# Gated two-layer block: routing weights spread by DMA through DRAM, second product of a pair on GpSimd, fp32 down projection, four PSUM banks for gate and up

### Which function is being tuned?

```python
x = x + tanh(g_xattn[0]) * L0_xattn(layernorm(x), ctx)   # A: 8 experts, top 2
x = x + tanh(g_ffn[0])   * L0_ffn(layernorm(x))          # B: below
x = x + tanh(g_xattn[1]) * L1_xattn(layernorm(x), ctx)   # C: attention, 16 heads
x = x + tanh(g_ffn[1])   * L1_ffn(layernorm(x))          # D: ternary weights, gelu

# B
combine = 2.5 * normalised sigmoid scores of the 8 chosen experts, 0 elsewhere
g = silu(einsum('th,eih->tei', h, w_gate))
u = einsum('th,eih->tei', h, w_up)
routed = einsum('tei,ehi->th', g * u * combine[:, :, None], w_down)
shared = silu(h @ sh_gate.T) * (h @ sh_up.T) @ sh_down.T
out = routed + shared
```

### What does the change do?

The routing weights of a chunk are copied to SBUF in fp32, stored to DRAM (64 KB), and for each pair read back with each row repeated over 64 partitions (256 KB in SBUF), into a ring of four buffers. The product with them moves from VectorE, which read them in PSUM, to GpSimd, which reads both operands in SBUF. Its fp32 result goes to the down projection as it is: four fp32 matmuls with fp32 weights replace twelve fp16 ones, and the split into halves is gone from ScalarE and GpSimd. The PSUM bank of the spread weights joins gate and up, which now have two sets of two banks. The fp32 down weights are loaded as they are, by two DMAs in sub-layer A, where before they were split into halves. A few pieces of C move by one or two steps.

```diff
+    RING = 4
-        wdn = sb("wdn", [P, 2, NP * P], F16)
+        wdn = sb("wdn", [P, NP * P], F32)
-        b_cT = sb("b_cT", [P, 2, CT], F16)
+        b_cT = sb("b_cT", [E32, CT], F32)
-        b_su = sb("b_su", [P, 2, CT], F32)
-        b_act = sb("b_act", [P, 2, CT], F32)
-        b_ah = sb("b_ah", [P, LAG + 1, CT], F16)
-        b_al = sb("b_al", [P, LAG + 1, CT], F16)
+        b_su = sb("b_su", [P, RING, CT], F32)
+        b_act = sb("b_act", [P, RING, CT], F32)
...
-        GU, SPREAD = (ps4[:, 2, :], ps4[:, 0, :], ps4[:, 3, :]), ps4[:, 1, :]
+        GU = ps4[:, 2:4, :], ps4[:, 0:2, :]
...
# SyncE
+            def store_comb(c):
+                sp.wait_ge(b_cT_ready, c + 1)
+                sp.dma_start(comb_rows[c % 2, :, :], b_cT[:, :]).then_inc(comb_stored, 16)
+                sp.wait_ge(comb_stored, 16 * (c + 1))
+
+            def load_spread(c, e):
+                q = PAIRS * c + e
+                at_least(sp, b_act_ready, q + 1 - RING)
+                src = comb_rows[c % 2, 2 * e:2 * e + 2, :].unsqueeze(1).to_broadcast([2, SEQ, CT])
+                sp.dma_start(b_sp[:, q % RING, :], src).then_inc(b_sp_loaded[q % RING], 16)
...
# GpSimd
-            def low_part(c, e):
-                n = NP * c + e
-                pool.wait_ge(b_ah_ready, n + 1)
-                at_least(pool, b_down_done, n - LAG)
-                pool.tensor_tensor(b_al[:, n % (LAG + 1), :], b_act[:, n % 2, :], b_ah[:, n % (LAG + 1), :],
-                                   ALU.subtract).then_inc(b_al_ready, 1)
+            def weigh_pair(c, e):
+                n, q = NP * c + e, PAIRS * c + e
+                pool.wait_ge(b_u_used, n + 1)
+                pool.wait_ge(b_sp_loaded[q % RING], 16 * (q // RING + 1))
+                at_least(pool, b_down_done, n + 1 - RING)
+                pool.tensor_tensor(b_act[:, n % RING, :], b_su[:, q % RING, :], b_sp[:, q % RING, :], ALU.mult)\
+                    .then_inc(b_act_ready, 1)
...
# ScalarE
-            def act_hi(c, e):
...
-                act.activation(b_ah[:, n % (LAG + 1), :], b_act[:, n % 2, :], ACT.Copy).then_inc(b_ah_ready, 1)
...
# VectorE, pair
-                    TT(b_su[:, n % 2, :], u_bank(n), b_silu[:, n % 2, :], ALU.mult).then_inc(b_u_used, 1)
-                    dve.wait_ge(b_u_used, n + 1)
-                    dve.wait_ge(b_spread_ready, PAIRS * c + e + 1)
-                    at_least(dve, b_al_ready, n - 1)
-                    TT(b_act[:, n % 2, :], SPREAD, b_su[:, n % 2, :], ALU.mult).then_inc(b_act_ready, 1)
+                    at_least(dve, b_act_ready, q + 1 - RING)
+                    TT(b_su[:, q % RING, :], u_bank(n), b_silu[:, n % 2, :], ALU.mult).then_inc(b_u_used, 1)
...
# TensorE, gate_up
                     at_least(pe, b_u_used, n)
-                    if c >= 2:
-                        pe.wait_ge(c_pT_copied, BP * (c - 2) + 2)
-                else:
-                    at_least(pe, b_u_used, n - 1)
+                if e < 2 and c >= 2:
+                    pe.wait_ge(c_pT_copied, BP * (c - 2) + 2 + e)
+                if e >= 2:
+                    pe.wait_ge(b_silu_ready, n - 1)
                 split_mm(g_bank(n), wpart(wgu_g, e), x).then_inc(b_g_ready, 1)
-                at_least(pe, b_silu_ready, n)
-                if e == 0 and c >= 2:
-                    pe.wait_ge(c_pT_copied, BP * (c - 2) + 3)
+                if e >= 2:
+                    pe.wait_ge(b_u_used, n - 1)
                 split_mm(u_bank(n), wpart(wgu_u, e), x).then_inc(b_up_ready, 1)
-
-            def spread(c, e):
...
-                pe.matmul(SPREAD, w, b_cT[:, c % 2, :], start=True, stop=True).then_inc(b_spread_ready, 1)
# TensorE, down
-                    last = split_mm(ps_out[:, t], (b_ah[:, n % (LAG + 1), t], b_al[:, n % (LAG + 1), t]),
-                                    wpart(wdn, e), start=(e == 0 and j == 0), stop=(e == NP - 1), shared=True)
+                    last = pe.matmul(ps_out[:, t], b_act[:, n % RING, t], wdn[:, e * P:(e + 1) * P],
+                                     start=(e == 0 and j == 0), stop=(e == NP - 1), skip_group_check=True)
```

More of the change, by code:

```diff
@@ L149, in build_flamingo @@
         tg = sb("tg", [P, 4], F32)
-        tgs = sb("tgs", [P, 4], F32)
         ident = sb("ident", [P, P], F32)
@@ L159, in build_flamingo @@
         headmask = sb("headmask", [P, 4], F32)
-        sel = sb("sel", [P, PAIRS, 2, SEQ], F16)
         half_pow = sb("half_pow", [P, NT], F32)
@@ L281, in build_flamingo @@
         b_combT_ready = sem("b_combT_ready")
-        b_ch_ready = sem("b_ch_ready")
-        b_cl_ready = sem("b_cl_ready")
+        b_cT_ready = sem("b_cT_ready")
+        comb_stored = sem("comb_stored")
+        b_sp_loaded = [sem(f"b_sp_loaded{n}") for n in range(RING)]
+        wdn_loaded = sem("wdn_loaded")
         b_g_ready = sem("b_g_ready")
         b_up_ready = sem("b_up_ready")
-        b_spread_ready = sem("b_spread_ready")
         b_silu_ready = sem("b_silu_ready")
@@ L289, in build_flamingo @@
         b_act_ready = sem("b_act_ready")
-        b_ah_ready = sem("b_ah_ready")
-        b_al_ready = sem("b_al_ready")
+        b_shared_ready = sem("b_shared_ready")
         b_down_done = sem("b_down_done")
@@ L364, in build_flamingo @@
         a_scan0, a_scan1, a_pos, a_tmp = (scratch(b_act, n) for n in range(4))
-        a_m16 = b_ah[:, 0, 0:NT * E8].rearrange("p (t e) -> p t e", e=E8)
+        a_m16f = b_act[:, 3, :].bitcast(F16)[:, 0:NT * E8]
+        a_m16 = a_m16f.rearrange("p (t e) -> p t e", e=E8)
         a_xn = [b_silu[:, n, :].rearrange("p (j d) -> p j d", d=P) for n in range(2)]
@@ L368, in build_flamingo @@
         b_stage = [cbuf[:, n * H // 2:(n + 1) * H // 2] for n in range(2)]
-        spare = b_al[:, :, :].rearrange("p a t -> p (a t)")
+        spare = b_act[:, 2, :].bitcast(F16)
         iota_i, iota_col = spare[:, 0:2 * P].bitcast(I32), spare[:, 2 * P:4 * P].bitcast(F32)
@@ L373, in build_flamingo @@
         iota_rep = wgu_g[:, :, :].rearrange("p a n -> p (a n)")[:, 0:P * NT].rearrange("p (b j) -> p b j", j=NT)
-        place_in = [w[:, :, :].rearrange("p a n -> p (a n)")[:, 0:P * NT].rearrange("p (b j) -> p b j", j=NT)
-                    for w in (wgu_u, wdn)]
+        place_in = [w[:, 0:P * NT].rearrange("p (b j) -> p b j", j=NT)
+                    for w in (wgu_u[:, :, :].rearrange("p a n -> p (a n)"), wdn[:, :].bitcast(F16))]
         block_of = [cbuf[:, n * BLOCKS * NT // 2:(n + 1) * BLOCKS * NT // 2].bitcast(F16)
@@ L389, in build_flamingo @@
         y_slots = nc.dram_tensor("y_slots", (NTILE * ROWS, P), F32).ap()
+        comb_rows = nc.dram_tensor("comb_rows", (2, E32, CT), F32).ap()
+        b_sp = stage[:, 0, :].rearrange("p (n t) -> p n t", n=RING)
         ps4 = ctx.enter_context(nc.psum_tensor("ps4", [P, 4, 512], F32))
@@ L411, in build_flamingo @@
              (cols(watt, 3 * P, P), wo_d), (cols(wgu_g, PAIRS * P, P), sh_gate_d),
-             (cols(wgu_u, PAIRS * P, P), sh_up_d), (cols(wdn, PAIRS * P, P), sh_down_d)],
+             (cols(wgu_u, PAIRS * P, P), sh_up_d)],
         ] + [[(cols(w, at, H // 2), d[:, at:at + H // 2])]
-             for w, d in ((wgu_g, w_gate_d), (wgu_u, w_up_d), (wdn, w_down_d)) for at in (0, H // 2)]
+             for w, d in ((wgu_g, w_gate_d), (wgu_u, w_up_d)) for at in (0, H // 2)]
         NBJ = len(B_JOBS)
@@ L424, in build_flamingo @@
         STATS = (0, 3), (3, NC)
-        N_CONST = 13
+        N_CONST = 12
         GX0, GF0, GX1, GF1 = 0, 2, 1, 3
@@ L434, in xchunk @@
             return x_sb[:, bass.ds(c * JT, JT), :]
-        S = dict(scores0=16, probs_T3=0, weighted=(1, 1), heads_norm=(1, 1), norm_C=0, rstd_C=0,
-                 normalise_C=2, T_C=3, C_hi=4, C_lo=3, q_pe=5, q_act=6, q_lo=7, ctx_hi=0, ctx_lo=1, k_pe=6,
-                 k_act=8, k_lo=7, masks=11, v_pe=8, v_dve=8, gelu_hi=0, gelu_lo=2, d_out=5, d_update=5, o_T=4,
+        S = dict(scores0=16, probs_T3=0, weighted=(1, 1), heads_norm=(1, 1), norm_C=0, rstd_C=1,
+                 normalise_C=2, T_C=3, C_hi=3, C_lo=3, q_pe=5, q_act=6, q_lo=7, ctx_hi=0, ctx_lo=1, k_pe=6,
+                 k_act=8, k_lo=9, masks=11, v_pe=8, v_dve=8, gelu_hi=0, gelu_lo=2, d_out=5, d_update=5, o_T=4,
                  o_hi=5, o_lo=5, project=6, c_update=7, norm_D=7, rstd_D=7, normalise_D=9, T_D=11, D_hi=11,
                  D_lo=14, weigh=4, combine=5, norm_B=6, rstd_B=6, normalise_B=8, T_B=10, B_hi=10, B_lo=10,
-                 route=12, score=12, groups=12, mask=13, top=13, comb_T=15, comb_hi=14, comb_lo=14, gather=8)
+                 route=12, score=12, groups=12, mask=13, top=13, comb_T=15, comb_copy=15, gather=8)
         def has(c):
             return 0 <= c < NC
-        GU, SPREAD = (ps4[:, 2, :], ps4[:, 0, :], ps4[:, 3, :]), ps4[:, 1, :]
+        GU = ps4[:, 2:4, :], ps4[:, 0:2, :]
         SC = (ps2, ps4[:, 2:4, :], ps4[:, 0:2, :], ps2)
@@ L463, in g_bank @@
         def g_bank(n):
-            return GU[2 * (n % NP) % 3]
+            return GU[n % NP % 2][:, 0, :]
         def u_bank(n):
```

(90 more changed lines are left out.)

### Where does the old version spend its time?

One profiled execution on the slowest core, in us unless ns is written; L12 is line 12 of the kernel. 1 busy time (PEld: TensorE's weight loads), 2 busy tenths in 40 slices (PEclk: granted clock), 3 DMA queues, 4 the chain that ended last, 5 costly groups with the idle time before them and its releaser, 6 DMA issues.

```text
span 859.4 us, 20637 instructions
## 1 busy us (share of the span) xinstructions
PE 666.9 (78%) x7452; PEld 464.0 (54%) x7452; DVE 606.2 (71%) x1362; ACT 504.6 (59%) x913; POOL 456.6 (53%) x445
## 2 busy tenths in 40 slices
PE   6047988996079696897899689789789978998663
PEld 6045777775036354564566366466456645666352
DVE  4994887865167678779769778867976876775540
ACT  2645775663246383674686487387468647565533
POOL 6538875750648385277269339519726723633122
PEclk9999999999569999999899899899989989997675
DMA  9522562362100000000001001000000000000000
GB/s 305 178 60 60 158 179 73 79 73 57 31 19 17 10 14 22 5 14 23 5 2 41 12 1 29 20 5 27 22 5 2 26 1 2 25 3 5 10 13 13
DMA packets 32098, 35.34 MB, mean 41 GB/s; under 512 B 5152, under 2 KB 26144, under 8 KB 31232
## 3 DMA queue, kind: packets, MB, share of 16 engines
q1 hardware_dynamic: 27456, 24.71, 9.4%
q0 software_dynamic: 4544, 9.32, 4.9%
HBM read 24.70 MB, written 9.31 MB: 40 GB/s over the span
## 4 chain that ended last, share of the span: by engine, by line
PE 44%; DVE 27%; issue 9%; POOL 8%; ACT 7%; DMA 3%; SPq 0%; DVEq 0%; ACTq 0%; POOLq 0%
PE ps L1528 7%; PE ps L1529 6%; PE ps L1530 6%; DVE b_act L1378 3%; PE ps L1751 3%; DVE b_su L1374 3%; POOL b_al L636 3%; PE ps L1758 2%; PE ps L1684 2%; POOL stage L685 2%; DVE stage L1237 2%; PE ps_out L1528 2%; ACT w L912 2%; PE ps_misc L1778 2%; PE ps_out L1529 2%
## 5 line engine op out<-in xcount | busy, mean ns | idle before, releaser
L636 POOL TENSOR_TENSOR b_al<-b_act,b_ah 128x512 f16<-128x512 f32 x136 | 157.5, 1161 | 116.1 <-ACT b_ah L891 115.4
L884 ACT ACTIVATE b_silu<-ps 128x512 f32<-128x512 f32 x136 | 80.5, 592 | 68.2 <-PE ps L1530 67.4
L663 POOL DMA_INDIRECT a_rows<-x_rows,slot_token x78 | 94.0, 1205 | 46.7 <-issue 17.6
L1374 DVE TENSOR_TENSOR b_su<-ps,b_silu 128x512 f32<-128x512 f32 x128 | 88.0, 688 | 41.5 <-ACT b_silu L884 25.5
L891 ACT ACTIVATE b_ah<-b_act 128x512 f16<-128x512 f32 x136 | 85.1, 625 | 34.6 <-DVE b_act L1378 32.5
L1528 PE MATMUL ps_out<-wdn,b_ah 128*128 128x128 f16 x544 | 101.9, 224 | 2.8 <-POOL b_al L636 2.3
L1378 DVE TENSOR_TENSOR b_act<-ps,b_su 128x512 f32<-128x512 f32 x128 | 88.5, 692 | 19.0 <-POOL b_al L636 11.6
L1529 PE MATMUL ps_out<-wdn,b_ah 128*128 128x128 f16 x544 | 101.7, 224 | 0.0
L1530 PE MATMUL ps_out<-wdn,b_al 128*128 128x128 f16 x544 | 101.5, 223 | 0.0
L1684 PE MATMUL ps<-b_cT,sel 128*128 128x512 f16 x128 | 50.7, 396 | 53.6 <-DVE b_act L1378 52.1
L685 POOL DMA_INDIRECT stage<-y_slots,idx_u x64 | 61.6, 963 | 35.5 <-DMA y_slots<-a_y 23.5
(11 more groups left out here) (309 smaller groups left out, 2029.0 us busy)
## 6 DMA issues: line engine op xcount, KB each, us to landing
y_slots<-a_y SPq DMA_DIRECT2D x39, 128.0 KB, 1.9
stage<-a_w SPq DMA_DIRECT2D x2, 1024.0 KB, 11.2
x_rows<-a_rows SPq DMA_DIRECT2D x8, 256.0 KB, 2.3
cxC_f<-ctxT SPq DMA_DIRECT2D x8, 256.0 KB, 3.0
out<-a_r SPq DMA_DIRECT2D x8, 256.0 KB, 2.4
a_rows<-x_rows,slot_token POOLq DMA_INDIRECT x78
a_r<-ctxT SPq DMA_DIRECT2D x1, 1024.0 KB, 5.4
cbuf<-ctxT SPq DMA_DIRECT2D x1, 1024.0 KB, 9.7
```

Of the source, the lines that this page charges most:

```text
L636: pool.tensor_tensor(b_al[:, n % (LAG + 1), :], b_act[:, n % 2, :], b_ah[:, n % (LAG + 1), :], ALU.subtract).then_inc(b_al_ready, 1)
L663: pool.indirect_dma_start(a_rows[:, k % 4, h, :], None, x_rows, at)\
L884: act.activation(b_silu[:, n % 2, :], g_bank(n), ACT.Silu, scale=1.0 / WSCALE)\
L1374: TT(b_su[:, n % 2, :], u_bank(n), b_silu[:, n % 2, :], ALU.mult).then_inc(b_u_used, 1)
```

### How fast was the old version?

| | before |
|---|---|
| time, median of 3 runs | 859.91 us |
| the profiled execution's own time | 861.11 us |
| its span, first to last instruction | 859.4 us |
| mean granted TensorE clock | 0.917 of full |
| TensorE busy | 666.9 us (78%) |
| VectorE busy | 606.2 us (71%) |
| ScalarE busy | 504.6 us (59%) |
| GpSimd busy | 456.6 us (53%) |
| DMA | 35.34 MB, mean 41 GB/s |

### What did the forecast say?

TensorE and GpSimd, both near 41 us, were to limit a round's steps. Eight rounds gaining 5 us make 40, less some 4 for the first DRAM trip, plus about 2 from fewer weight splits: 820 us, between 792 and 848.

### Did it help?

Run time went up by 24.3%.

The kernel after takes 1069.08 us (median of 4 runs, 1067.65 to 1070.80) against 859.93 us before: 1.243 times as long, with a 95% interval of 1.241 to 1.246. The forecast was 820 us, between 792 and 848.

A forecast was written before the change was run, and what follows sets the result against it.

The forecast's parts named there:

- The first trip through DRAM costs some 4 us: Routing weights' way through DRAM: the first trip adds some 4 us, set against eight rounds' gain of 40 us.
- The rival that was named: GpSimd's product takes 2 us, over 51 us a round, kernel about 885 us; slower by over 0.2%: 0.11.
- GpSimd's busy time in a round: GpSimd exchanges 1.16 us for a product of 1.34 to 1.41 us: about 3 us more on 37.5 a round.
- The sizes on TensorE: A pair loses the 0.22 us spread; its down projection goes from 0.65 to 0.87 us; the two cancel.
- Fewer weight splits in the expert phase: Expert phase: fewer weight splits return about 2 us.
- the 0.5 us a round for a higher clock: Stretch of scores and softmax: order kept, 0.5 us a round allowed for a higher clock at its start.
- the second set of banks and the lighter VectorE should return about 4 to 5: The 17 steps of a round: about 4 to 5 of TensorE's 8 us of idle time come back.
- VectorE also became lighter by less than forecast: VectorE in the steps: loses 0.69 us a pair, 11 us a round.

### Why was the prediction wrong?

The main cause of the 209 us is the load of the spread routing weights. Its access pattern has an outermost size of 2, and it moves at the pace of two DMA engines of 16: 128 loads of 256 KB took 712.6 us, 5.57 us a pair and 89 of the 91.9 us of a round, while the 16 engines together were busy for 16%. With that load split into two of 64 partitions, and nothing else changed, the kernel took 849.98 us instead of 1069.08. With the same shape but 128 different rows as the source it took 1074.71 us, so it is the shape and not the repeated reading. The count of two engines rests on three figures: the packets' time (1488 us more in 713 us), the two 2 KB packets that are under way for 85% of a round, and the 4-byte packets that end a load, two for a load of this shape and sixteen for each half of the split one. The traces don't say which engine carried a packet. The Trainium skill, page "DMA: Bandwidth & Descriptors", section "Why a DMA increments its semaphore by 16 and not by 1", says that the number of engines is the largest one up to 16 that divides the slowest size above 1 of both access patterns. By that rule the load of 2 x 64 x 512 gets two engines and one of 64 x 512 gets sixteen; the packets and the two times, 1069 and 850 us, agree.

The step that failed is "The first trip through DRAM costs some 4 us". It counted the trip's latency, once, and gave the loads of the other 127 pairs no price at all. As a latency it was about right: with the loads split, the store lands after 1.6 us and a load after 3.0 us. A ring of four buffers hides latency but not a rate: each load takes 5.57 us of the queue and a pair took 2.9 us of the steps (48.80 us for 17), so the ring ran empty. The share of busy DMA (6 to 8% in a round before) suggested room that these loads couldn't use. The same backlog held up the rest of the queue: a context load of 256 KB landed after 12.1 us instead of 3.0.

The rival that was named, a GpSimd product of 2 us, was the wrong one: the product took 1.27 us, and GpSimd's busy time in a round grew by 0.94 us with the loads split (41.94 to 42.88), where about 3 us were forecast.

The sizes on TensorE were right. The fp32 down projection of a pair was put at 0.87 us; here it is at full clock, in the kernel with the split loads (start, length; a fp32 matmul has two records, so x8 is the four of a pair):

```profile
449.77 1.05 PE L1683 MATMUL ps_out<-wdn,b_act 128*128 128x128 f32 x8
450.66 0.38 PE L1521 MATMUL ps<-B_hi,wgu_g 128*128 128x512 f16 x1
```

The next product starts 0.89 us later, and TensorE's busy time in a round is 62.29 us for 61.85 before. Fewer weight splits in the expert phase returned nothing there: its last tile ends at about 211 us in both kernels, where 2 us had been forecast. Nor did the 0.5 us a round for a higher clock come: the clock of a round is 0.95 in both.

A second step failed behind the first: "the second set of banks and the lighter VectorE should return about 4 to 5" us a round. With the loads split the round is 71.7 us, as before. Most of TensorE's idle time comes from VectorE's routing block (the next chunk's scores, masks and top 8), some 11 us in VectorE's list with the product of only one pair inside, and one more bank for gate and up doesn't bridge that. With the block left out after the first chunk, the kernel with the split loads took 787.89 us instead of 849.98, and the kernel before 805.15 instead of 860.50. Idle TensorE in a round fell from 9.4 to 2.5 us in the one and from 9.9 to 4.1 us in the other. Of what is left without the block, the change gives back 1.4 us a round (63.1 to 61.7), where 4 to 5 were forecast. VectorE also became lighter by less than forecast, 7.35 us a round where it was 11: in the same round, operations that grew longer take about 4 us more (the last section tells of them). The gain of 10 us that the change does have with the split loads lies at the ends: in the profiled executions the second chunk's update of x starts 7.5 us earlier, the last two rounds take 4.0 and 3.1 us less, and the tail without B takes 4.1 us more.

### What carries over to other kernels?

Before a transfer is put on a path that every step waits for, price its rate as well as its latency: bytes of one step, time for them in that very access pattern, against the length of the step. Look at the outermost size of a DMA's pattern; a broadcast written as 2 x 64 rows took 5.57 us where two of 64 rows kept up with the pairs. A DMA share of 16% that never falls and never rises can be a saturated path.

When one engine's idle time is to be returned by lightening another, find the instructions that stand in the list just before the idle time ends; here they were routing operations that the change doesn't touch.

### What did the runs show of the hardware that was not expected?

Some VectorE operations took several times as long beside a GpSimd operation that reads two operands in SBUF, and with the change it struck others than before. Mean times of four groups, in the kernel before:

```profile
L1398 DVE TENSOR_SCALAR cbuf<-c_khl,headmask 128x1024 f16<-128x1024 f16 x32 | 25.0, 787 | 0.0
...
L1313 DVE TENSOR_TENSOR b_mx<-b_scb 128x64 f32<-128x64 f32 x8 | 10.4, 1298 | 0.3
...
L1320 DVE TENSOR_TENSOR b_t<-b_t 128x32 f32<-128x32 f32 x8 | 2.4, 297 | 0.3
...
L1330 DVE COPY b_g<-b_g 128x16 f32<-128x16 f32 x8 | 1.4, 181 | 0.3
```

And three of them in the kernel with two loads:

```profile
L1394 DVE TENSOR_SCALAR cbuf<-c_khl,headmask 128x1024 f16<-128x1024 f16 x32 | 31.6, 992 | 1.3 <-issue 1.3
...
L1325 DVE TENSOR_TENSOR b_t<-b_t 128x32 f32<-128x32 f32 x8 | 8.0, 998 | 0.3
L1335 DVE COPY b_g<-b_g 128x16 f32<-128x16 f32 x8 | 6.3, 790 | 0.3
```

An operation on 32 elements a partition went from 0.30 to 1.00 us on average, and these three groups together from 28.8 to 45.9 us, some 2 us a round. But `b_mx`, on 64 elements, was as slow before: 1.30 us on average, where the operation of the same shape behind it takes 0.21. In the trace the long ones end with a GpSimd operation beside them. Here is one in the kernel with two loads, and the GpSimd product in that time:

```profile
463.03 1.80 DVE L1325 TENSOR_TENSOR b_t<-b_t 128x32 f32<-128x32 f32 x1
```

```profile
463.50 1.28 POOL L651 TENSOR_TENSOR b_act<-b_su,stage 128x512 f32<-128x512 f32 x1
```

They end at 464.83 and 464.78 us. In the kernel before, a `b_mx` of 1.61 us ends at 473.04 us, and GpSimd's subtraction `b_al`, which also reads two operands in SBUF, at 472.95. In the kernel after, where GpSimd stands waiting for the slow loads, the group of `b_mx` takes 0.23 us on average and that of `b_t` 0.19. So the effect isn't new with the product; what changed is which operations it strikes. The Trainium skill, page "SBUF — State Buffer", section "SBUF: two separate sides", says that VectorE and GpSimd share a pair of ports under an exclusive lock, which VectorE needs for operations in a two-port mode, or with two SBUF inputs beside a GpSimd operation that reads SBUF. These rows fit that, but no run here took GpSimd's operation away alone, so it isn't shown that the lock is the cause, nor why an operation that is recorded as starting first, as this one is by 0.47 us, ends last.
